# Linear attention with lanes half a round apart, queries spread by ScalarE copies, and a later output projection in the softmax attention

## The edit

In the softmax attention the buffers of z are doubled, one for each head of a pair, and the output projection of a head runs half a pair later: at head g TensorE projects the output of head g - 2 where it projected that of g - 1. The residual of a batch is added in the second pair of the next batch, where it was added in the first.

In the linear attention the two lanes no longer go through a round together. The stage becomes nine steps without a loop; in step j batch j (`now`) goes through chunk products, outputs, projection and second norm, batch j - 1 (`back`) through its feed-forward part, and batch j + 1 (`coming`) through its first norm, projections and decays. The queries are spread over the heads by eight ScalarE copies a tile, each with a per-partition scale of 0 or 1 for its head; GpSimd has no part in it. The high half of the normed rows is copied by ScalarE from PSUM, where VectorE cast it from SBUF. The roots of the first norm are solved for each lane by itself, where one solution served both.

```diff
-        zT = [m.sb(f"zT{i}", [P, S], F32R) for i in "hl"]
+        zT = [[m.sb(f"zT{i}{a}", [P, S], F32R) for i in "hl"] for a in range(2)]
...
-                    if first and a == 0 and not start:
-                        project_out(g - 1, NH - 1, False).then_inc(o_done.sem, 1)
-                    elif first and a == 1:
+                    if first and not start:
+
+                        out = project_out(g - 2, a, NH - 2 + a, False)
+                        if a == 1:
+                            out.then_inc(o_done.sem, 1)
+                    elif place == "second" and a == 0:
                         if not (isinstance(b, int) and b == 0):
 
                             pe.wait_ge(o_used.sem, o_used.after(b - 1, 1))
-                        project_out(g - 1, 0, True)
-                    elif not start:
-                        project_out(g - 1, p * 2 + a - 1, False)
+                        project_out(g - 2, a, 0, True)
+                    elif not first:
+                        project_out(g - 2, a, p * 2 + a - 2, False)
...
+                    if place == "second" and a == 0 and not (isinstance(b, int) and b == 0):
+                        add_residual(b - 1)
...
-                    if place == "first" and a == 0 and not start:
-                        add_residual(b - 1)
...
-        def rounds(eng, body):
-
-            with eng.Fori(0, B // 2 - 1) as i:
-                body(i, True)
-            body(B // 2 - 1, False)
+        def steps():
+
+
+            def batch(n):
+                return (lanes[n % 2], n // 2) if 0 <= n < B else None
+
+            return [(batch(j), batch(j - 1), batch(j + 1)) for j in range(B + 1)]
...
-            def spread_queries(ln, i, t):
-
-                if t == 0:
-                    pool.wait_ge(ln.qk_used.sem, ln.qk_used.done(i))
-                if t >= 2:
-
-                    pool.wait_ge(ln.a_done.sem, ln.a_done.after(i, t - 1))
-                for c in range(2):
-                    at = slice(t * P + c * chunk, t * P + (c + 1) * chunk)
-                    src = ln.qe[:, at].rearrange("p (o n) -> p o n", o=1).to_broadcast([P, heads, chunk])
-                    own = own_head[:].rearrange("p (h o) -> p h o", o=1).to_broadcast([P, heads, chunk])
-                    ins = nc.gpsimd.tensor_tensor(ln.qx[t % 2][:, c], src, own, ALU.mult)
-                ins.then_inc(ln.qx_done.sem, 1)
-
...
+            for now, back, coming in steps():
+                if back:
+                    for c in range(3):
+                        act_low(*back, c)
+                if coming:
+                    scale_rows(*coming)
+                if back:
+                    act_low(*back, 3)
+                if coming:
+                    shift_rows(*coming)
+                if back:
+                    for c in range(4, ki):
+                        act_low(*back, c)
+                if now:
+                    scale_gate(*now)
+                if back:
+                    last_sum(*back)
...
-            def projections(ln, i):
+            def low_rank(ln, i):
                 pe.wait_ge(ln.whole_done.sem, ln.whole_done.after(i, 1))
...
+                pe.wait_ge(ln.ht_high.sem, ln.ht_high.after(i, 1))
                 for k in range(KD):
                     mm = nc.tensor.matmul(ln.X[0:rank, 0, :], low1[:, k, :], ln.turned[:, k, :], start=(k == 0), stop=(k == KD - 1))
                 mm.then_inc(ln.low_done.sem, 1)
+
+            def queries_keys(ln, i):
...
+            def turn_rows(ln, i):
+                if i:
+                    pe.wait_ge(ln.f_done.sem, ln.f_done.done(i - 1))
+                inputs(ln, i, ln.hn_done, ln.hn)
+
+            def attention_core(now, back):
+
+
+                between = {0: [(state_updates, 0)], 1: [(chunk_products, 0)], 2: [(chunk_products, 1), (state_updates, 1)],
+                           3: [(chunk_products, 2)], 4: [(chunk_products, 3)]}
+                for c in range(ki):
+                    if now:
+                        for part, t in between.get(c, []):
+                            part(*now, t)
+                    if back and c >= 2:
+                        down(*back, c - 2)
+                    if back:
+                        gate_up(*back, c)
+
             pe.wait_ge(small_loaded, 80)
-            for ln in lanes:
-                inputs(ln, 0, ln.hn_done, ln.hn)
...
+            for now, back, coming in steps():
+                attention_core(now, back)
+                if now:
+                    outputs(*now, 0, chunks // 2)
+                if coming:
+                    turn_rows(*coming)
+                if back:
+                    down(*back, ki - 2)
+                    down(*back, ki - 1)
+                if now:
+                    outputs(*now, chunks // 2, chunks)
+                if coming:
+                    low_rank(*coming)
+                    decay_logits(*coming)
+                    queries_keys(*coming)
+                if now:
+                    inputs(*now, now[0].on_done)
+                if coming:
+                    values_gates(*coming, 0)
+                    values_gates(*coming, 1)
+                if now:
+                    project_out(*now)
+                if coming:
+                    values_gates(*coming, 2)
+                    values_gates(*coming, 3)
+                    keys_by_token(*coming)
+                if now:
+                    inputs(*now, now[0].h2_done)
 
...
+                    ins = nc.scalar.activation(ln.hT[0][:, k, :], ln.X[:, k, :], ACT.Copy, scale=norm_cols[:, n // 2, k:k + 1])
+                ins.then_inc(ln.ht_high.sem, 1)
 
...
+            def spread_queries(ln, i, t):
+
+
+                if t == 0:
+                    act.wait_ge(ln.qk_used.sem, ln.qk_used.done(i))
+                if t >= 2:
+                    act.wait_ge(ln.a_done.sem, ln.a_done.after(i, t - 1))
+                src = ln.qe[:, t * P:(t + 1) * P].rearrange("p (c n) -> p c n", c=2)
+                for h in range(heads):
+                    ins = nc.scalar.activation(ln.qx[t % 2][:, :, h, :], src, ACT.Copy, scale=own_head[:, h:h + 1])
+                ins.then_inc(ln.qx_done.sem, 1)
+
...
+            for now, back, coming in steps():
                 for c in range(ki):
-                    for ln in lanes:
-                        activate(ln, i, c)
-                    for ln in lanes:
-                        act_high(ln, i, c)
-                    if c in (3, 4) and more:
-                        ln = lanes[c - 3]
-                        squares(ln, i + 1, ln.pre, ln.h0_done, ln.sq1)
-
-            rounds(act, body)
+                    if now and c < TILES:
+                        spread_queries(*now, c)
+                    if back:
+                        activate(*back, c)
+                        act_high(*back, c)
+                    if now and c == 1:
+                        silu_of_gates(*now)
+                    if coming and c == 3:
+                        squares(*coming, coming[0].pre, coming[0].h0_done, coming[0].sq1)
+                if coming:
+                    whole(*coming, 1)
+                if now:
+                    head_squares(*now)
+                if coming:
+                    copy_low(*coming)
+                    decay_logs(*coming)
+                    decay_exps(*coming)
+                    decay_lns(*coming)
+                if now:
+                    out_high(*now)
+                if coming:
+                    values_gates(*coming, 0)
+                    values_gates(*coming, 1)
+                    decays(*coming)
+                    values_gates(*coming, 2)
+                if now:
+                    squares(*now, now[0].h0, now[0].x1_done, now[0].sq3)
+                if coming:
+                    values_gates(*coming, 3)
+                    copy_keys(*coming)
+                if now:
+                    whole(*now, 3)
 
         @block.vector
...
-            def halve(ln, i, n):
+            def moments(ln, i):
+                front_links[ln.q](norm(ln, i, front_links[ln.q]))
+                ln_root.solve(front_links[ln.q], slice(ln.q, ln.q + 1))
+
+            def first_root(ln, i):
+                dve.wait_ge(ln.sq1.sem, ln.sq1.done(i))
+                front_links[ln.q](nc.vector.tensor_scalar(rms1_root.v[:, ln.q], ln.sq[:], 1.0 / D, rms_eps, ALU.mult, ALU.add))
+                rms1_root.solve(front_links[ln.q], slice(ln.q, ln.q + 1))
+
+            def low_half(ln, i, n):
                 src = ln.turned if n == 1 else ln.whole
                 dve.wait_ge(ln.whole_done.sem, ln.whole_done.after(i, n))
-                nc.vector.tensor_copy(ln.hT[0][:], src).then_inc(ln.ht_link.sem, 1)
-                dve.wait_ge(ln.ht_link.sem, ln.ht_link.after(i, n))
+                dve.wait_ge(ln.ht_high.sem, ln.ht_high.after(i, n))
                 low(nc, ln.hT[1][:], src, ln.hT[0][:]).then_inc(ln.ht_ready.sem, 1)
...
+            def states(ln, i, lo, hi):
+                if lo == 1:
```

(137 more changed lines are left out.)

231 lines of the change are left out of this document (55 added, 176 removed).

## What the kernel has to compute

```python
    def _L0_attn_ref(x, W_Q, W_K, W_V, W_O):
        import jax, jax.numpy as jnp
        import numpy as np
        import math
        D_MODEL = 256
        N_HEADS = 16
        D_HEAD = 128
        BATCH = 2
        SEQ = 256
        d_head = W_Q.shape[1]
        seq_len = x.shape[1]
        scale = 1.0 / math.sqrt(d_head)
        q = jnp.einsum('bsd,hed->bhse', x, W_Q)
        k = jnp.einsum('bsd,hed->bhse', x, W_K)
        v = jnp.einsum('bsd,hed->bhse', x, W_V)
        scores = jnp.einsum('bhse,bhme->bhsm', q, k) * scale
        causal = jnp.triu(jnp.ones((seq_len, seq_len), dtype=bool), k=1)
        scores = jnp.where(causal, jnp.float32(-1000000000.0), scores)
        pattern = jax.nn.softmax(scores, axis=-1)
        z = jnp.einsum('bhsm,bhme->bhse', pattern, v)
        out = jnp.einsum('bhse,hde->bsd', z, W_O)
        return out
...
        def rmsnorm(x, w):
            return x * jax.lax.rsqrt(jnp.mean(x * x, axis=-1, keepdims=True) + EPS) * w

        def _gla(h, wq, wk, wv, gk_w1, gk_w2, gk_b, wg, gnorm_w, wo):
            Bb, Tt, _ = h.shape
            nc = Tt // CHUNK

            def split(t, hd):
                t = t.reshape(Bb, nc, CHUNK, H, hd)
                return jnp.transpose(t, (1, 0, 3, 2, 4))
            q = split(h @ wq, HK) * HK ** (-0.5)
            k = split(h @ wk, HK)
            v = split(h @ wv, HV)
            g = split(jax.nn.log_sigmoid(h @ gk_w1 @ gk_w2 + gk_b) / GATE_NORM, HK)
            mask = jnp.tril(jnp.ones((CHUNK, CHUNK), jnp.float32))

            def step(S, inp):
                qc, kc, vc, gc = inp
                b = jnp.cumsum(gc, axis=-2)
                qe = qc * jnp.exp(b)
                A = jnp.einsum('bhik,bhjk->bhij', qe, kc * jnp.exp(-b)) * mask
                o = jnp.einsum('bhck,bhkv->bhcv', qe, S) + jnp.einsum('bhij,bhjv->bhiv', A, vc)
                bl = b[:, :, -1:, :]
                S = jnp.exp(bl[:, :, 0, :])[..., None] * S + jnp.einsum('bhck,bhcv->bhkv', kc * jnp.exp(bl - b), vc)
                return (S, o)
            S0 = jnp.zeros((Bb, H, HK, HV), h.dtype)
            _, o = jax.lax.scan(step, S0, (q, k, v, g))
            o = jnp.transpose(o, (1, 0, 3, 2, 4)).reshape(Bb, Tt, H, HV)
            gate = (h @ wg).reshape(Bb, Tt, H, HV)
            o = rmsnorm(o, gnorm_w) * gate * jax.nn.sigmoid(gate)
            return o.reshape(Bb, Tt, VAL_DIM) @ wo
        h = rmsnorm(x, norm1_w)
        x = x + _gla(h, wq, wk, wv, gk_w1, gk_w2, gk_b, wg, gnorm_w, wo)
        h2 = rmsnorm(x, ffn_norm_w)
        ffn = jax.nn.silu(h2 @ w_gate) * (h2 @ w_up) @ w_down
        return x + ffn
...
    x = L0_attn_x
    mod = (_silu(L0_c) @ L0_wmod).reshape(L0_c.shape[0], 6, 1, -1)
    sa, ca, ga, sb, cb, gb = (mod[:, 0], mod[:, 1], mod[:, 2], mod[:, 3], mod[:, 4], mod[:, 5])
    ga = (2 * (ga >= 0) - 1) * jnp.maximum(jnp.abs(ga), 0.25)
    gb = (2 * (gb >= 0) - 1) * jnp.maximum(jnp.abs(gb), 0.25)
    h = _layernorm(x, axis=-1) * (1 + ca) + sa
    x = x + ga * _L0_attn_ref(h, L0_attn_W_Q, L0_attn_W_K, L0_attn_W_V, L0_attn_W_O)
    h = _layernorm(x, axis=-1) * (1 + cb) + sb
    x = x + gb * _L0_ffn_ref(h, L0_ffn_w_router, L0_ffn_w_gate, L0_ffn_w_up, L0_ffn_w_down, L0_ffn_amplitudes, L0_ffn_expert_scale, L0_ffn_shared_w_gate, L0_ffn_shared_w_up, L0_ffn_shared_w_down)
    mod = (_silu(L1_c) @ L1_wmod).reshape(L1_c.shape[0], 6, 1, -1)
    sa, ca, ga, sb, cb, gb = (mod[:, 0], mod[:, 1], mod[:, 2], mod[:, 3], mod[:, 4], mod[:, 5])
    ga = (2 * (ga >= 0) - 1) * jnp.maximum(jnp.abs(ga), 0.25)
    gb = (2 * (gb >= 0) - 1) * jnp.maximum(jnp.abs(gb), 0.25)
    h = _layernorm(x, axis=-1) * (1 + ca) + sa
    x = x + ga * _L1_attn_ref(h, L1_attn_norm1_w, L1_attn_wq, L1_attn_wk, L1_attn_wv, L1_attn_gk_w1, L1_attn_gk_w2, L1_attn_gk_b, L1_attn_wg, L1_attn_gnorm_w, L1_attn_wo, L1_attn_ffn_norm_w, L1_attn_w_gate, L1_attn_w_up, L1_attn_w_down)
    h = _layernorm(x, axis=-1) * (1 + cb) + sb
    x = x + gb * _L1_ffn_ref(h, L1_ffn_w_gate, L1_ffn_w_up, L1_ffn_w_down)
    return x
```

## Where the time went without the edit

| what | before |
|---|---|
| time, median of 3 runs | 2928.67 us (2926.82 to 2933.03) |
| the profiled execution, its own time | 2929.63 us |
| its span | 2928.0 us |
| TensorE (PE) busy | 2533.8 us, 87% |
| VectorE (DVE) busy | 1958.4 us, 67% |
| ScalarE (ACT) busy | 1246.7 us, 43% |
| GpSimd (POOL) busy | 429.6 us, 15% |
| first stages to 1480 us: TensorE busy, granted clock | 1389.74 us, 0.99 |
| first TensorE instruction of the linear attention | 1915.50 us |
| last GpSimd instruction of the linear attention | ends at 2585.45 + 2.34 us |

### One profiled run, no edit

One profiled execution on the slowest core, in us unless ns is written; L12 is line 12 of the kernel. 1 busy time (PEld: TensorE's weight loads), 2 busy tenths in 40 slices (PEclk: granted clock), 3 DMA queues, 4 the chain that ended last, 5 costly groups with the idle time before them and its releaser, 6 DMA issues. The chain is left out here.

```text
span 2928.0 us, 46541 instructions
## 1 busy us (share of the span) xinstructions
PE 2533.8 (87%) x15592; PEld 2185.6 (75%) x15592; DVE 1958.4 (67%) x4607; ACT 1246.7 (43%) x2816; POOL 429.6 (15%) x377
## 2 busy tenths in 40 slices
PE   5999999999999999999959998467868787749997
PEld 3898888889898898889847877446647574638886
DVE  4777676776767767676666676465655656338997
ACT  2555555555555555555533323132413232225553
POOL 4600000000000000000012222141514234130000
PEclk7999999999999999999979999777979798879999
DMA  4311111121111211111121111201010000020111
GB/s 150 112 51 67 50 67 50 43 73 50 66 43 48 72 46 66 50 50 60 43 74 31 40 30 39 92 1 40 15 40 15 29 12 24 10 88 23 56 40 40
DMA packets 82829, 146.42 MB, mean 50 GB/s; under 512 B 6288, under 2 KB 60064, under 8 KB 82096
## 3 DMA queue, kind: packets, MB, share of 16 engines
q1 hardware_dynamic: 80176, 136.76, 13.2%
q0 software_dynamic: 2560, 8.39, 0.9%
HBM read 61.15 MB, written 16.88 MB: 27 GB/s over the span
## 5 line engine op out<-in xcount | busy, mean ns | idle before, releaser
L585 ACT ACTIVATE att_probs<-att_probs,att_neg_top 128x128 f32<-128x128 f32 (+3 forms) x512 | 283.7, 555 | 335.7 <-DVE att_neg_top L675 331.8
L675 DVE CUSTOM_DVE_ANT_0 att_probs<-att_work,keep_causal 128x128 f32<-128x128 f32 (+3 forms) x512 | 229.3, 488 | 126.4 <-PE att_work L66 114.1
L782 POOL TENSOR_TENSOR moe_weightsl<-moe_raw,moe_weightsh 128x2048 fp32r<-128x2048 f32 x2 | 9.6, 4823 | 1374.0 <-ACT moe_weightsh L766 1374.0
L64 PE MATMUL att_proj<-att_hTh,att_staged 128*128 128x512 f32 x512 | 201.6, 394 | 9.3 <-DVE att_hTl L71 6.6
L71 DVE TENSOR_TENSOR att_probs_tl<-att_work,att_probs_th 128x384 fp32r<-128x384 f32 (+1 forms) x384 | 206.0, 591 | 0.8 <-ACT att_probs_th L597 0.8
L66 PE MATMUL att_proj<-att_hTh,att_staged 128*128 128x512 f32 x512 | 202.2, 395 | 0.0
L65 PE MATMUL att_proj<-att_hTl,att_staged 128*128 128x512 f32 x512 | 202.1, 395 | 0.0
L565 ACT ACTIVATE att_qkTh<-att_proj 128x512 fp32r<-128x512 f32 x256 | 148.3, 587 | 89.1 <-PE att_proj L66 89.1
L480 PE MATMUL att_work<-keep_ident,att_probs 128*128 128x128 f32 x1280 | 164.7, 276 | 19.4 <-DVE att_probs L683 19.3
L597 ACT ACTIVATE att_probs_th<-att_work 128x384 fp32r<-128x384 f32 (+1 forms) x384 | 174.1, 533 | 14.8 <-PE att_work L480 14.8
L71 DVE TENSOR_TENSOR att_qkTl<-att_proj,att_qkTh 128x512 fp32r<-128x512 f32 x256 | 164.9, 682 | 20.7 <-ACT att_qkTh L565 20.7
(11 more groups left out here) (357 smaller groups left out, 7400.5 us busy)
## 6 DMA issues: line engine op xcount, KB each, us to landing
att_staged<-att_w_qk SPq DMA_DIRECT2D x128, 512.0 KB, 2.9
att_x_in<-in_x_dram SPq DMA_DIRECT2D x8, 512.0 KB, 6.0
att_raw<-in_wqk_dram POOLq DMA_DIRECT2D x16, 256.0 KB, 3.2
att_x_res<-in_x_dram SPq DMA_DIRECT2D x8, 512.0 KB, 4.6
x<-att_raw SPq DMA_DIRECT2D x8, 512.0 KB, 3.3
moe_x<-x SPq DMA_DIRECT2D x8, 512.0 KB, 5.2
moe_residual<-x SPq DMA_DIRECT2D x8, 512.0 KB, 4.6
x<-moe_y SPq DMA_DIRECT2D x8, 512.0 KB, 3.3
```

The costliest lines, as they stand in the source:

```text
L64: nc.tensor.matmul(out, still[0], moving[0], start=start, stop=False, **kw)
L585: nc.scalar.activation(row, row, ACT.Exp, bias=neg_top[:, i:i + 1], scale=-1.0, accum_out=total[:, i:i + 1]).then_inc(exp_done.sem, 1)
L675: nc.vector.tensor_tensor_reduce(out=probs[:, off[i]:off[i + 1]], in0=work[:, bank, col:col + n], in1=keep["causal"][:, S - n:S], scale=-s ...
L782: self.nc.gpsimd.tensor_tensor(self.halves[1][:, at], self.raw[:, at], self.halves[0][:, at].bitcast(F32), ALU.subtract).then_inc(self.rea ...
```

## On the chip

The edit saved 1.7% of the run time.

| what | before | changed |
|---|---|---|
| time, median | 2930.85 us (2926.82 to 2934.98) | 2879.78 us (2875.91 to 2883.59) |
| ratio | | 0.9826, 95% interval 0.9802 to 0.9849 |
| span of the profiled execution (its own time 2875.91 us) | 2928.0 us | 2874.0 us |
| softmax attention: last addition of the residual starts | 1488.5 us | 1445.6 us |
| mixture of experts: from there to its last addition | 384.6 us | 384.7 us |

The kernel became 51 us faster. The profiled span fell by 54 us, and the two traces say where: 43 us in the softmax attention and only 12 us in the linear attention. Single traces vary by some us: in three more traces with the changed attention code, its last addition starts at 1448.8 to 1449.5 us, 39 to 40 us earlier than before. The time against 2876 us forecast looks like a full hit, but the two parts of the sum were 18 and 35 us.

A forecast was written before the change was run, and what follows sets the result against it. It took TensorE to bound the softmax attention and one lane's chain to bound each linear attention step. Savings of 31 + 4 us in the linear and 18 in the softmax attention, 53 us, gave 2876 us, range 2838 to 2918.

The forecast's parts named there:

- the two parts of the sum: Softmax attention, 18 us off, and linear attention, 35 us off, in the forecast of 2876 us.
- the wait for z of 21.0 us: First attention stage: the later output projection can remove TensorE's wait for z's low half, saving 15 to 20 us.
- a step of 75 us: Linear attention: blocks about 34 us, outputs 11, norm chain about 30, making 75 us against 83.6.
- 22 + 55 + 7 x 75 + 39 = 641 us against 672: Linear attention: first projections 22 us, first step 55, seven steps of 75, last step 39; 31 us off.
- the first and the last term: Linear attention: 22 us of first projections and about 39 us for the ninth step.
- the two in the middle: Linear attention: a first step of about 55 us and seven steps of 75 us each.
- the head start: Start of the linear attention: beginning with one lane's norms gives 4 us more.
- this hold: Linear attention's feed-forward blocks: ScalarE held once by the next lane's squares, within about 34 us for six blocks.
- the stretched low halves: Linear attention: VectorE's low halves, 3.26 us each beside GpSimd's spreading, lose their stretching when that spreading leaves.
- a ScalarE copy: Linear attention's query spreading: about 0.3 us per 128x128 copy, 2.3 us a tile, mostly hidden under a gate-and-up product.
- the strongest way to the other side: Linear attention: in-order VectorE and ScalarE queues keep steps at 84 us, kernel about 2939 us; chance of slower 0.08.

## Afterwards

### Why the time was forecast right, and its parts were not

**The main cause: TensorE's wait in the softmax attention.** Of the 51 us, 40 come from the softmax attention; with that part of the change alone the kernel took 2890.1 us against 2930.5. TensorE is busy there for 1389.7 of 1480 us, so what it loses is lost to the kernel. In the second half of each pair it had only ten transposes between the product with the values and the output projection, and ScalarE's copy and VectorE's subtraction of z were not done by then. With the projection a head later, on buffers of its own, its operands are long there. The wait alone, put back into the changed kernel, brought back 30 us: the kernel took 0.993 of the time of before and not 0.9826.

**Forecast: the later projection can remove the wait for z of 21.0 us, 15 to 20 us of the time. The mechanism was right, the term was mis-sized.** This part gave 40 us. First, 21.0 us were TensorE's rows of 51 waits, 0.4 us each; but each cost 0.64 us, as the start of the projection moved by 0.64 us against the transposes and the pair went from 21.65 to 21.00 us. The row of the weight load showed 32.7 us for these 51 waits, 0.64 us each, in the trace of before already. Second, the stretch of 1300 us was not the stage, which has 57 such waits: 57 at 0.64 us are 36 us. Some of it comes back as another wait: TensorE's for the probabilities was 8.7 us between 100 and 1400 us with the wait for z put back, and 15.8 us in the changed kernel. That leaves about 29 us as an estimate, and the wait put back cost 30 us.

About 10 us more, by the times, came from the borders of batches. In the traces they are 2.1 us a batch: from the second batch on, a batch took 179.4 us before, 177.3 in the changed kernel with the wait for z put back, and 173.9 in the changed kernel. Before, VectorE had two things to do there ahead of a head's row maxima that it now does a pair later: the residual, and the moments of the next batch, which wait for their transfer, 1.54 us in the case shown. Behind each of them TensorE waits for the probabilities of that head, 0.42 and 1.27 us; neither wait is in the trace with the wait for z put back. VectorE first, then TensorE:

```profile
604.50 1.23 DVE L709 TENSOR_TENSOR att_raw<-att_o_ps,att_gate 128x1024 f32<-128x1024 f32 x1 [0.41 <-PE att_o_ps L502]
605.75 1.23 DVE L711 TENSOR_TENSOR att_raw<-att_raw,att_x_res 128x1024 f32<-128x1024 f32 x1
...
615.90 1.41 DVE L210 BATCH_NORM_STATS2 att_stats<-att_x_in 128x6 f32<-128x256 f32 x4 [1.54 <-DMA att_x_in<-in_x_dram]
```

```profile
611.10 1.31 PE L480 MATMUL att_work<-keep_ident,att_probs 128*128 128x128 f32 x10 [0.42 <-DVE att_probs L683]
622.44 0.77 PE L480 MATMUL att_work<-keep_ident,att_probs 128*128 128x128 f32 x5 [1.27 <-DVE att_probs L683]
```

With the residual back at the end of the first pair a batch took 174.5 us and not 173.9, one wait of 0.4 us for the probabilities more; the times cannot tell it (ratio 0.9823 against 0.9826). So the moments and their transfer are likely the larger part of the 2.1 us, but that is not shown: they were not tried by themselves, nor was the residual in its old place in the middle of the first pair, nor the weights of a third pair that the change loads ahead of the loop.

**Forecast: a step of 75 us, 22 + 55 + 7 x 75 + 39 = 641 us against 672, and 4 more ahead of it, 35 us in all. The linear attention gave 8 us alone, and 12 in the trace.** Its length, from the last addition of the mixture of experts, was 697 to 707 us in four traces with the changed code and 712 and 715 us in two with that of before. In the changed kernel it measured 24 us of first projections, 65.7 of a first step, seven steps of 76.9 (538.5) and 38.9 of the last: 667 us against 672 before. So the first and the last term held, and the two in the middle failed: 5 us were gained there and not 31. Ahead of its first TensorE instruction stand 35.7 us and not 42.4, so the head start gave 7 us, where the sum had 4. In the first step nothing of a feed-forward part fills TensorE, which waits 9.3 us for VectorE's last mask ahead of the outputs; six state updates took VectorE 9.0 us there, beside three GpSimd products of 1024 columns, where the median of all 48 is 0.485 us each. In the later step that was taken apart the outputs (10.6 us, 11 forecast) and the norm chain (30.3 us, 30 forecast) came as forecast, and the six blocks took 37.6 us instead of 34. There ScalarE's queue stood at the next lane's squares for 4.0 us, waiting for GpSimd; for the last 1.5 of them the product of the fifth block was finished, and the squares themselves took 1.6 us more before ScalarE came to its gate. I had named this hold and priced it too low: with the squares one block later the blocks took 32.6 us, the whole step 71.0 instead of 78.5, and the kernel 2847.4 us against 2935.1 (2879.8 against 2930.9 for the changed kernel), by the ratios 34 us less. The part of the price that was left out is the clock: behind the rest the sixth product ran at a granted clock of 0.50 and took 5.5 us, without it at 1.00 and 3.0 us.

**Why the sum fitted all the same.** 22 us too little in one stage (18 against 40) stood against 27 too much in the other (35 against 8). The hit on 2876 us is luck in that, and no evidence for the sum behind it.

**Forecast: the stretched low halves leave with GpSimd's spreading. They left, but the spreading was not what stretched them.** The low half of the normed rows took VectorE 3.24 us and takes 1.22. Before, GpSimd was at that time in its last sums (2.67 and 3.35 us, from 2251.88 us), and the spreading began 27 us later:

```profile
2252.38 3.24 DVE L71 TENSOR_TENSOR gla_hTl<-gla_area,gla_hTh 128x1024 fp32r<-128x1024 f32 x1
```

```profile
2251.88 2.67 POOL L1560 TENSOR_TENSOR gla_t<-gla_t,gla_area 128x1024 f32<-128x1024 f32 x1
2254.50 3.35 POOL L1558 TENSOR_TENSOR gla_t<-gla_t,gla_gate 128x1024 f32<-128x1024 f32 x1
```

The step order parted them: with GpSimd spreading in the new order of steps every one of these low halves took 1.22 or 1.23 us too. The Trainium skill, SBUF — State Buffer, section "Who interferes with whom", says that a VectorE instruction with two inputs in SBUF contends with a GpSimd instruction that reads SBUF. Here the trace agrees, 3.24 us beside the sums and 1.22 us alone.

**Forecast: a ScalarE copy is about 0.3 us, a tile 2.3 us, and mostly hides. Right.** A tile took 2.4 us, and TensorE waited 5.4 us in all for copies by ScalarE. With GpSimd spreading in the same order of steps the kernel took 2904.7 us, 26 us more by the ratios; TensorE waited up to 4.3 us at a time for the copies, and the seven steps took 557.5 us instead of 538.5. Copies one after another cost less than the length of one: 305 ns against 392 ns. The Trainium skill, Perfetto Trace Analysis, section "Optimizing Scalar/DVE Operations", gives ScalarE a data-access overhead of about 93 ns on SBUF in engine time, and says that the profiled instruction has about twice that, as the half for the acknowledgement of the write overlaps with the next one. The 87 ns between 392 and 305 in this trace agree.

**Forecast, as the strongest way to the other side: a step of 84 us and 2939 us. It did not come,** but a part of its mechanism did: VectorE's and ScalarE's queues in order hold one lane behind the other. With the one hold on ScalarE taken away six steps went from 78.0 to 71.7 us on average, so it cost 6.3 us a step, not the whole overlap.

### What to carry to other kernels

Price a wait of TensorE by the start-to-start distance of the instructions around it, or by the row of its weight load, not by the idle time of the matmul row, and over the whole stage; here 0.39 us on the row was 0.64 us in the pair. When two lanes are set apart, look in each engine's list for the entry of one lane that waits for a third engine while the other lane's short operation is ready behind it: one such entry on ScalarE was worth 34 us, four times what setting the lanes apart had given. A forecast that lands by two errors of opposite sign shows itself only stage by stage, so compare the sum by its terms.

### What the runs showed of the hardware that was not expected

After a rest of 3.12 us ahead of a product of 12 matmuls, TensorE's granted clock in that product was 0.50 (the lower level, 1.2 GHz), and it took 5.5 us; without the rest it was 1.00 (2.4 GHz), and the same product took 3.0 us. In the trace of the changed kernel the rest ahead of this product was 3.04 to 3.14 us in six steps, and in five of them the product took as long as here. The late operand so cost nearly twice its own lateness.

In four traces with the same code of the softmax attention the second batch and later ones took 173.9 us each time, within 0.1 us, while the first batch took 176.4 us in one and 180.0 to 180.3 us in the other three; why is open. So the steady part of a stage shows a change of half a microsecond, where its whole length varies by 4 us between two single traces.
